# Attention in a gated cross-attention block: three-bank rings for scores and for tiles, narrow products back to back, the division turned on VectorE, the batch loop written out

## The chip, the cores and the metric

The kernel runs on one core of a Trainium2 chip (its five engines: TensorE, here PE for its matmuls and PEld for its weight loads; VectorE, DVE; ScalarE, ACT; GpSimd, POOL; SyncE, SP, which only issues DMAs). The metric is the device time of one launch in microseconds, as the median of several runs.

## The reference, cut to what matters

```python
# x, ctx: (4, 1024, 512); 16 heads of 32; D_K = 32
def attn(q, k, v):
    qh, kh, vh = proj(q, w_q, b_q), proj(k, w_k, b_k), proj(v, w_v, b_v)
    scores = einsum('bhsd,bhtd->bhst', qh, kh) / sqrt(D_K)
    out = einsum('bhst,bhtd->bhsd', softmax(scores, axis=-1), vh)
    return merge_heads(out) @ w_o.T + b_o
x = x + tanh(g_xattn) * attn(layernorm(x), ctx, ctx)
x = x + tanh(g_ffn) * ffn(layernorm(x))      # 512 -> 2048 -> 512, a piecewise linear GELU on a grid
```

Only the attention changes. Its softmax subtracts each query row's maximum, so the kernel has to know the maxima before it can take exponentials.

## The kernel before, in words

There are three passes. **The projections** (`project_pass`) make Q, K and V for 4096 tokens in 8 chunks of 512, 12 tiles a chunk (4 of K, 4 of V, 4 of Q), each tile 12 accumulating matmuls into one of `PBANKS` = 4 PSUM banks; ACT rounds a tile to its high part, DVE takes the rest (L471) and so frees the bank. **The attention** (`attend_pass`) is where the change lies. **Merge and feed-forward** passes follow and are untouched.

Attention works on groups of four heads. A *half* is one group with 512 of a batch's 1024 queries: 8 halves a batch, 32 in all. A half has 8 *steps* (one for each 128 keys), so there are 256 steps. The PE program writes a step out by hand, in `step` (L816):

- `scores` (L770): transposed scores for the exponentials, keys on the partitions, 98 rows deep. Rows 96 and 97 of the operand hold the negated row maxima as a high and a low part, so the product comes out with the maximum already taken off. Four matmuls of 512 columns a step, two to a double bank; ACT takes the exponentials of 1024 columns at once (L696).
- `scores_for_max` (L189): untransposed scores, queries on the partitions, 96 rows deep, only there so that DVE can reduce them to maxima (L200). 32 such tiles a half, four a step, eight tiles (two steps) ahead of a whole half. They go through a ring of two banks, so tile n waits until DVE has read tile n-2.
- `weigh_v` (L786): the weighted V, four heads side by side, each in 32 columns of the array, for the step before.
- `weigh_ones` (L811): the softmax denominators in the same narrow form, half the columns in each of two steps, from sums over two steps that POOL makes (L660).

These last two are the *narrow* products; L770 and L189 are the *wide* ones. The order in a step before is: two scores, tile, two scores, tile, V product, tile, denominators, tile.

When a half's 32 tiles are reduced, DVE makes `mneg`, PE transposes it into a tile bank (L194), DVE splits it into `m_hi` and `m_lo` (L210, L212), and SP copies both as single rows of 512 values per head into `qs` (`put_rows`, L175), for which the half's first score waits (`rows_in`, L767). The denominators of a half are copied out by ACT (L706), inverted by DVE in eight reciprocals of 64 columns, one a step (L732), and POOL multiplies (L665).

Order and queues: every engine runs its own written-out list; the first three batches are one loop body (`Fori`) run three times, the fourth is a second copy of it. SP's list has, for each half, the store of a finished half, the two row copies, and after every second half eleven bulk loads for the next batch (nine of Q and K, one of V, some 4 MB).

Of the kernel before, what the change touches and what calls it, by code (L numbers as in the profile page):

```python
# [29 lines left out]
P = 128  # L30
# [62 lines left out]
PS = 4  # L93
ONES_LAG = 4
N2 = NT // 2
QK_LOADS = 3 * (SB + 1)

# [6 lines left out]
class Lead:  # L104
# [4 lines left out]
    def __init__(self, nc, ctx, q_hi, q_lo, k_hi, k_lo, v_in):  # L109
# [9 lines left out]
        self.m_hi = m.sb("m_hi", [GH * QT, P], F32R)  # L119
        self.m_lo = m.sb("m_lo", [GH * QT, P], F32R)  # L120
        self.sm_ps = [m.ps(f"sm{i}") for i in range(2)]
# [8 lines left out]
        self.mT_done = m.sem("mT_done")  # L130
        self.m_hi_done = m.sem("m_hi_done")
        self.m_lo_done = m.sem("m_lo_done")
        self.rows_in = m.sem("rows_in")
# [7 lines left out]
        self.inv_done = m.sem("inv_done")  # L141
        self.o_done = m.sem("o_done")
# [28 lines left out]
    def put_rows(self, sp, b, h):  # L171
        g, half = place(h)
        sp.wait_ge(self.m_lo_done, HALVES * b + h + 1)
        for r, src in ((0, self.m_hi), (1, self.m_lo)):
            sp.dma_start(words(self.qs[g][STACK + r:STACK + r + 1, half]), words(src[:])).then_inc(self.rows_in, DMA)  # L175

    def scores_for_max(self, pe, b, n):
# [7 lines left out]
        if i == 1 and not (isinstance(b, int) and HALVES * b + h == 0):  # L185
            pe.wait_ge(self.m_lo_done, HALVES * b + h)
        if not (isinstance(b, int) and BTILES * b + n < 2):
            pe.wait_ge(self.sm_read, BTILES * b + n - 1)
        nc.tensor.matmul(self.sm_ps[n % 2][:], self.qs[g][0:STACK, half, j, st * P:(st + 1) * P],  # L189
                         self.ks[g][0:STACK, j, th * NT:(th + 1) * NT], start=True, stop=True).then_inc(self.sm_done, 1)  # L190

    def turn_maxima(self, pe, b, h):
        pe.wait_ge(self.mneg_done, HALVES * b + h + 1)
        self.nc.tensor.transpose(self.sm_ps[1][0:GH * QT, 0:P], self.mneg[:], self.ident[:]).then_inc(self.mT_done, 1)  # L194

    def maxima(self, dve, b, n):
# [3 lines left out]
        nc.vector.tensor_reduce(self.mx2[h % 2][:, i // SB, i % SB:i % SB + 1], self.sm_ps[n % 2][:],  # L200
# [5 lines left out]
    def split_maxima(self, dve, b, h):  # L206
        nc = self.nc
        n = HALVES * b + h + 1
        dve.wait_ge(self.mT_done, n)
        nc.vector.tensor_copy(self.m_hi[:], self.sm_ps[1][0:GH * QT, 0:P]).then_inc(self.m_hi_done, 1)  # L210
        dve.wait_ge(self.m_hi_done, n)
        nc.vector.tensor_tensor(self.m_lo[:], self.sm_ps[1][0:GH * QT, 0:P], self.m_hi[:].bitcast(F32),  # L212
                                ALU.subtract).then_inc(self.m_lo_done, 1)
# [1418 lines left out]
```

## Time and profile before

| | us |
|---|---|
| median of 3 runs | 2077.77 (2074.88 to 2079.16) |
| the profiled execution's own time | 2075.48 |
| its span, first to last instruction | 2073.7 |
| projections end, attention's first score | 303.6 |
| last matmul of attention's 256 steps ends | about 1300 |
| first load of the merge pass | 1308.2 |

How to read it: in the rows further on, `A.AA B.BB ENGINE Lnnn` is start, length, engine and line; `xN` is how many instructions were merged; `[t <-X]` is the time for which the engine was idle before it and what released it. A matmul whose weights could not be loaded ahead shows 0.50 us in place of 0.39. The granted clock is 1.00 at 2.4 GHz and 0.50 at 1.2 GHz.

### The profile page before, as it was taken

The page shows a single profiled execution, that of the slowest core. Times are in us where ns is not written, and L with a number is a line of the kernel's source. Part 1 is how long each engine was busy: PE and PEld are TensorE (multiplying, and loading weights), DVE is VectorE, ACT ScalarE, POOL GpSimd, SP SyncE. Part 2 cuts the span into 40 slices and gives each one's busy share as a digit, 9 for nine tenths or more (in the row PEclk, how much of TensorE's full clock was granted, in tenths as well). Part 3 has the DMA queues.
Part 4 walks back from the last instruction along what each step waited for, and adds up shares of the span by engine and source line. Part 5 has one row for each costly group of instructions (what it writes and reads, how often), then busy time and mean ns, then how long its engine had stood idle before and what let it go on. Part 6 is the DMA issues. An engine that isn't in the chain of part 4 may idle for free. (4 is left out here: it accounts for less than half of the span.)

```text
span 2073.7 us, 31961 instructions
## 1 busy us (share of the span) xinstructions
PE 1986.0 (96%) x10594; PEld 1251.4 (60%) x10594; DVE 1559.7 (75%) x2595; ACT 1059.5 (51%) x1398; POOL 976.0 (47%) x405
## 2 busy tenths in 40 slices
PE   7999999999999999999999999687899999999997
PEld 6888874444444444444444444465688888888886
DVE  6455657787767787777877875587779888888876
ACT  3232225555545555455555556355656556557554
POOL 1000007566656666566666667587234334334332
PEclk9999999999999999999999999899899999999999
DMA  6749367033303333123333000797101101101110
GB/s 248 262 163 317 139 200 157 7 83 83 78 24 66 83 83 80 37 56 78 83 82 78 12 12 12 237 339 270 67 1 62 61 0 61 61 3 57 62 41 22
DMA packets 117718, 200.20 MB, mean 97 GB/s; under 512 B 7632, under 2 KB 41424, under 8 KB 117584
## 3 DMA queue, kind: packets, MB, share of 16 engines
q1 hardware_dynamic: 117584, 198.48, 33.2%
q8 instruction: 76, 1.25, 0.3%
q14 instruction: 58, 0.48, 0.1%
HBM read 122.43 MB, written 75.50 MB: 95 GB/s over the span
## 5 line engine op out<-in xcount | busy, mean ns | idle before, releaser
L200 DVE TENSOR_REDUCE att_mx<-att_sm 128x1 f32<-128x512 f32 x1024 | 670.9, 675 | 206.4 <-PE att_sm L189 206.1
L660 POOL TENSOR_TENSOR att_psum<-att_probs 128x2048 f32<-128x2048 f32 x127 | 582.2, 4584 | 404.4 <-PE att_den L811 351.5
L696 ACT ACTIVATE att_probs<-att_st 128x1024 f32<-128x1024 f32 x512 | 497.4, 1022 | 428.0 <-PE att_st L770 367.2
L189 PE MATMUL att_sm<-att_ks,att_qs 96*128 96x512 f32 x1024 | 453.0, 449 | 5.7 <-DVE att_mx L200 5.4
L1375 POOL TENSOR_TENSOR ffn_a<-ffn_a,ffn_v 128x512 f32<-128x512 f32 x128 | 219.9, 1718 | 385.0 <-DVE ffn_v L1396 385.0
L189 PEld LDWEIGHTS att_sm<-att_ks,att_qs 96*128 96x128 f32 x1024 | 190.0, 188 | 343.1 <-DVE att_mx L200 221.1
L770 PE MATMUL att_st<-att_qs,att_ks 98*128 98x512 f32 x1024 | 324.5, 400 | 6.8 <-issue 4.5
L786 PE MATMUL att_o<-att_probs,att_vg 128*32 128x512 f32 x2048 | 276.6, 612 | 0.1
L770 PEld LDWEIGHTS att_st<-att_qs,att_ks 98*128 98x128 f32 x1024 | 194.8, 191 | 45.0 <-issue 11.0
L1318 ACT ACTIVATE ffn_g<-ffn_v,ffn_lower_bias 128x512 f32<-128x512 f32 x128 | 93.1, 728 | 233.9 <-DVE ffn_v L1396 233.9
L1529 PE MATMUL ffn_h<-ffn_x_hi,wf_hi 128*128 128x512 f32 x512 | 205.2, 401 | 4.3 <-DVE ffn_x_lo L1450 4.3
L1545 PE MATMUL ffn_acc<-wf_lo,ffn_y 128*128 128x512 f32 x512 | 203.1, 397 | 0.0
L1545 PE MATMUL ffn_acc<-wf_hi,ffn_y 128*128 128x512 f32 x512 | 202.4, 395 | 0.0
L1529 PE MATMUL ffn_h<-ffn_x_lo,wf_hi 128*128 128x512 f32 x512 | 202.3, 395 | 0.0
L1529 PE MATMUL ffn_h<-ffn_x_hi,wf_lo 128*128 128x512 f32 x512 | 201.7, 394 | 0.0
L811 PE MATMUL att_den<-att_psum,att_ones 128*32 128x256 f32 x2032 | 162.4, 392 | 0.0
L732 DVE RECIPROCAL att_den<-att_den 128x64 f32<-128x64 f32 x256 | 136.2, 538 | 27.3 <-ACT att_den L706 22.3
L1406 DVE TENSOR_TENSOR ffn_g<-ffn_g 128x512 f32<-128x512 f32 x128 | 104.9, 819 | 64.7 <-ACT ffn_g L1319 64.7
L378 POOL TENSOR_TENSOR prj_rstd<-prj_mv,prj_eps_half 128x4 f32<-128x4 f32 x8 | 1.6, 201 | 246.4 <-DVE prj_mv L454 246.4
L1529 PEld LDWEIGHTS ffn_h<-ffn_x_hi,wf_hi 128*128 128x128 f32 x512 | 97.2, 190 | 27.0 <-DVE ffn_x_lo L1450 4.4
L1529 PEld LDWEIGHTS ffn_h<-ffn_x_lo,wf_hi 128*128 128x128 f32 x512 | 96.7, 189 | 24.9
L1529 PEld LDWEIGHTS ffn_h<-ffn_x_hi,wf_lo 128*128 128x128 f32 x512 | 96.7, 189 | 22.6
(135 smaller groups left out, 2699.2 us busy)
## 6 DMA issues: line engine op xcount, KB each, us to landing
att_qs<-q_hi SPq DMA_DIRECT2D x64, 256.0 KB, 9.9
att_ks<-k_hi SPq DMA_DIRECT2D x32, 512.0 KB, 9.8
prj_ct<-in_ctxT SPq DMA_DIRECT2D x8, 1024.0 KB, 9.6
prj_xt<-in_x SPq DMA_DIRECT2D x8, 1024.0 KB, 11.8
k_hi<-prj_kh SPq DMA_DIRECT2D x8, 1024.0 KB, 5.0
k_lo<-prj_kl SPq DMA_DIRECT2D x8, 1024.0 KB, 7.1
v<-prj_vt SPq DMA_DIRECT2D x8, 1024.0 KB, 4.4
att_qs<-q_lo SPq DMA_DIRECT2D x32, 256.0 KB, 8.3
```

Of the source, the lines that this page charges most:

```text
L189: nc.tensor.matmul(self.sm_ps[n % 2][:], self.qs[g][0:STACK, half, j, st * P:(st + 1) * P], self.ks[g][0:STACK, j, th * NT:(th + 1) * NT], ...
L200: nc.vector.tensor_reduce(self.mx2[h % 2][:, i // SB, i % SB:i % SB + 1], self.sm_ps[n % 2][:], AX_X, ALU.max).then_inc(self.sm_read, 1)
L660: nc.gpsimd.tensor_tensor(psum[q % 2][:], probs[:, slot], probs[:, slot + 1], ALU.add).then_inc(sum_done, 1)
L696: nc.scalar.activation(probs[:, s % PS, 2 * p:2 * p + 2], st_ps[p][:], ACT.Exp, scale=SCALE).then_inc(exp_done, 1)
L732: ins = nc.vector.reciprocal(den[h % 2][:, e * E8:(e + 1) * E8], den[h % 2][:, e * E8:(e + 1) * E8])
L770: mm = nc.tensor.matmul(st_ps[p][:, j % 2], ks[g][0:MROWS, j, kt * P:(kt + 1) * P], qs[g][0:MROWS, half, j], start=True, stop=True)
L786: mm = nc.tensor.matmul(o_ps[j * DH:(j + 1) * DH], vg[g][:, kt, j * DH:(j + 1) * DH], probs[:, s % PS, j], start=(kt == 0), stop=(kt == KT ...
L811: mm = nc.tensor.matmul(den_ps[j * DH:(j + 1) * DH, cols], ones[:], psum[q % 2][:, j, cols], start=first and part == 0, stop=last and part ...
L1375: nc.gpsimd.tensor_tensor(a[:, b], a[:, b], v[:, b], ALU.subtract).then_inc(f_done, 1)
L1406: nc.vector.tensor_tensor(g1[:, b], g1[:, b], g0[:, b], ALU.subtract).then_inc(d_done, 1)
L1529: mm = nc.tensor.matmul(h_ps[s % HB][:], lhsT, rhs, start=(j == 0), stop=(j == len(products) - 1))
L1545: mm = nc.tensor.matmul(acc[t][:], lhsT, rhs, start=(f == 0 and j == 0), stop=(f == KF - 1 and j == len(products) - 1))
```

## The change

1. `scores_for_max` has a ring of three banks in place of two; `scores` a ring of three single banks in place of two double ones, so each of a step's four scores has its own wait and its own exponential of 512 columns. The projections give up a bank: `PBANKS` goes from 4 to 3.
2. The order of a step becomes score, tile, four times over, then the V product, then the denominators.
3. The maxima are turned on DVE: `mneg` is split into high and low parts as it lies, and one 32x32-block transpose makes rows, which four DMAs of 32 pieces of 32 values put in place. The PE transpose and its waits go.
4. The denominators are turned by a DVE transpose out of PSUM (which frees the bank), one reciprocal takes 16 columns in place of 512, and a second transpose spreads the result. ACT's copy and the eight reciprocals go.
5. The batch loops are written out four times on every engine.

```diff
-PBANKS = 4
+PBANKS = 3
+RING = 3
+SCORES = GH * KT
+def back(i):
+    return RING if i >= RING else i + 1 + (SCORES - 1 - i) % RING
@@ put_rows
-        sp.wait_ge(self.m_lo_done, HALVES * b + h + 1)
-        for r, src in ((0, self.m_hi), (1, self.m_lo)):
-            sp.dma_start(words(self.qs[g][STACK + r:STACK + r + 1, half]), words(src[:])).then_inc(self.rows_in, DMA)
+        sp.wait_ge(self.m_turned, HALVES * b + h + 1)
+        for w in range(P // DH):
+            sp.dma_start(words(self.qs[g][STACK:MROWS, half]).rearrange("r j (s u) -> r (j s) u", u=P)[:, :, w * DH:(w + 1) * DH],
+                         self.m_rows[w * DH:(w + 1) * DH]).then_inc(self.rows_in, DMA)
@@ scores_for_max
-            pe.wait_ge(self.sm_read, BTILES * b + n - 1)
-        nc.tensor.matmul(self.sm_ps[n % 2][:], ...
+            pe.wait_ge(self.sm_read, BTILES * b + n - back(i) + 1)
+        nc.tensor.matmul(self.sm_ps[i % RING][:], ...
@@ turn_maxima, now on DVE
+        dve.wait_ge(self.mneg_done, n)
+        nc.vector.tensor_copy(self.m_parts[:, 0], self.mneg[:]).then_inc(self.m_hi_done, 1)
+        dve.wait_ge(self.m_hi_done, n)
+        nc.vector.tensor_tensor(self.m_parts[:, 1], self.mneg[:], words(self.m_parts[:, 0]), ALU.subtract).then_inc(self.m_lo_done, 1)
+        dve.wait_ge(self.m_lo_done, n)
+            dve.wait_ge(self.rows_in, P // DH * DMA * (n - 1))
+        nc.vector.transpose(self.m_rows[:], words(self.m_parts[:]).rearrange("p r c -> p (r c)")).then_inc(self.m_turned, 1)
@@ ACT
-                for p in range(2):
-                    nc.scalar.activation(probs[:, s % PS, 2 * p:2 * p + 2], st_ps[p][:], ACT.Exp, ...
+                for j in range(GH):
+                    nc.scalar.activation(probs[:, s % PS, j], st_ps[(GH * s + j) % SCORES % RING][:], ACT.Exp, ...
-                nc.scalar.copy(den[h % 2][:], den_ps[:]).then_inc(den_read, 1)
@@ DVE, the division of half h
-                ins = nc.vector.reciprocal(den[h % 2][:, e * E8:(e + 1) * E8], den[h % 2][:, e * E8:(e + 1) * E8])
+            def spread(b, h):
+                nc.vector.transpose(den[h % 2][:], den_ps[:]).then_inc(den_read, 1)
+            def invert(b, h):
+                nc.vector.reciprocal(inv[:], den[h % 2][:].rearrange("p (c w) -> p c w", w=DH)[:, :, 0:1]).then_inc(inv_short, 1)
+            def gather(b, h):
+                nc.vector.transpose(den[h % 2][:].rearrange("p (c w) -> p c w", w=DH),
+                                    inv[:].broadcast_to([P, NT // DH, DH])).then_inc(inv_done, 1)
+            DIVIDE = {(0, 0): spread, (0, 2): invert, (1, 2): gather}
@@ PE, a step
-                if exists(b, s, BSTEPS):
-                    scores(b, s, 0)
-                    for n in tiles[0:1]:
-                        lead.scores_for_max(pe, b, n)
-                    scores(b, s, 1)
-                    if turn:
-                        lead.turn_maxima(pe, b, s // KT + 1)
+                for j in range(GH):
+                    if exists(b, s, BSTEPS):
+                        scores(b, s, j)
+                    for n in tiles[j:j + 1]:
+                        lead.scores_for_max(pe, b, n)
                 if s >= 1 and exists(b, s - 1, BSTEPS):
                     weigh_v(b, s - 1)
-                for n in tiles[1:3] if turn else tiles[2:3]:
-                    lead.scores_for_max(pe, b, n)
                 if s >= ONES_LAG:
                     weigh_ones(b, (s - ONES_LAG) // 2, s % 2)
-                for n in tiles[3:4]:
-                    lead.scores_for_max(pe, b, n)
@@ every engine
-            with pe.Fori(0, BATCH - 1) as b:
+            for b in range(BATCH):
```

In `DIVIDE`, (0, 0) means ahead of the first reduce of the half's twelfth step, (0, 2) ahead of the third, and (1, 2) ahead of the third of the step after. `turn_maxima` stands right behind the reduce of tile 31.

## Rows read from the trace of the kernel before

**Rows 1.** Page, part 1: busy us of each engine, share of span, instructions.

```profile
PE 1986.0 (96%) x10594; PEld 1251.4 (60%) x10594; DVE 1559.7 (75%) x2595; ACT 1059.5 (51%) x1398; POOL 976.0 (47%) x405
```

**Rows 2.** Stretch 700:800: PE, PEld, DVE, ACT, POOL busy (x); clock; DMA; GB/s.

```profile
700.00:800.00 100.00, 100.00 (x628) 45.37 (x628) 79.58 (x140) 53.78 (x58) 64.62 (x18) 1.00 0.21 49
```

**Rows 3.** Groups by line, 500 to 1200 us: busy, mean ns | idle before.

```profile
L200 DVE TENSOR_REDUCE att_mx<-att_sm 128x1 f32<-128x512 f32 x711 | 464.8, 674 | 148.0 <-PE att_sm L189 147.9
L660 POOL TENSOR_TENSOR att_psum<-att_probs 128x2048 f32<-128x2048 f32 x89 | 408.0, 4585 | 266.4 <-PE att_den L811 266.4
L696 ACT ACTIVATE att_probs<-att_st 128x1024 f32<-128x1024 f32 x356 | 345.7, 1022 | 308.8 <-PE att_st L770 257.3 <-POOL att_psum L660 51.2
...
L732 DVE RECIPROCAL att_den<-att_den 128x64 f32<-128x64 f32 x178 | 96.4, 542 | 5.0 <-issue 5.0
...
L212 DVE TENSOR_TENSOR att_m_lo<-att_sm,att_m_hi 16x128 fp32r<-16x128 f32 x22 | 6.1, 278 | 0.8
```

**Rows 4.** Timeline of PE, one step of eight wide matmuls (start, length, line).

```profile
703.18 0.63 PE L770 MATMUL att_st<-att_qs,att_ks 98*128 98x512 f32 x2
...
703.88 0.62 PE L770 MATMUL att_st<-att_qs,att_ks 98*128 98x512 f32 x2
...
704.67 1.06 PE L786 MATMUL att_o<-att_probs,att_vg 128*32 128x512 f32 x8
705.67 0.50 PE L189 MATMUL att_sm<-att_ks,att_qs 96*128 96x512 f32 x1
706.10 0.64 PE L811 MATMUL att_den<-att_psum,att_ones 128*32 128x256 f32 x8
706.67 0.50 PE L189 MATMUL att_sm<-att_ks,att_qs 96*128 96x512 f32 x1
707.01 0.63 PE L770 MATMUL att_st<-att_qs,att_ks 98*128 98x512 f32 x2
```

**Rows 5.** Timeline of PE near attention's end: steps without score tiles.

```profile
1287.19 1.06 PE L786 MATMUL att_o<-att_probs,att_vg 128*32 128x512 f32 x8
1288.07 0.61 PE L811 MATMUL att_den<-att_psum,att_ones 128*32 128x256 f32 x8
1288.62 1.20 PE L770 MATMUL att_st<-att_qs,att_ks 98*128 98x512 f32 x4
1289.74 1.06 PE L786 MATMUL att_o<-att_probs,att_vg 128*32 128x512 f32 x8
```

**Rows 6.** PE timeline: V product, step 9; loop's end; V product, step 246.

```profile
342.88 1.06 PE L786 MATMUL att_o<-att_probs,att_vg 128*32 128x512 f32 x8
...
570.98 0.72 PE L770 MATMUL att_st<-att_qs,att_ks 98*128 98x512 f32 x2 [2.33 <-issue]
...
1271.87 1.07 PE L786 MATMUL att_o<-att_probs,att_vg 128*32 128x512 f32 x8
```

**Rows 7.** DVE timeline: a reduce behind a lone matmul; three in a row.

```profile
706.21 0.69 DVE L200 TENSOR_REDUCE att_mx<-att_sm 128x1 f32<-128x512 f32 x1 [0.54 <-PE att_sm L189]
...
861.04 1.92 DVE L200 TENSOR_REDUCE att_mx<-att_sm 128x1 f32<-128x512 f32 x3
```

**Rows 8.** DVE and ACT timeline, projections: Q tiles 0, 1 and 3.

```profile
149.39 1.38 DVE L471 SCALAR_TENSOR_TENSOR prj_ql<-prj_pj,prj_bqk,prj_qh 128x512 fp32r<-128x512 f32 x2
...
154.36 0.69 ACT L400 ACTIVATE prj_qh<-prj_pj,prj_bqk 128x512 fp32r<-128x512 f32 x1 [2.06 <-PE prj_pj L521]
```

**Rows 9.** Timeline of PE: the first score of the second half.

```profile
335.93 0.73 PE L770 MATMUL att_st<-att_qs,att_ks 98*128 98x512 f32 x2 [2.29 <-DMA att_qs<-att_m_lo]
```

**Rows 10.** The line of the row copies: issue ns, then time to landing.

```profile
L175 SPq DMA_DIRECT2D att_qs<-att_m_lo x32: 577/583/592, 286.3 to 1273.1; - x32
...
DMA to landing us min/median/max: 1.8/1.8/7.3
```

**Rows 11.** Timeline: the last denominator copied, the last product.

```profile
1300.20 0.59 ACT L706 COPY att_den<-att_den 128x512 f32<-128x512 f32 x1 [1.99 <-PE att_den L799]
...
1304.39 1.26 POOL L665 TENSOR_TENSOR att_o_fin<-att_o_raw,att_den 128x512 f32<-128x512 f32 x1 [6.43 <-DVE att_den L732]
```

More of the change, by code:

```diff
@@ L581, in attend_pass @@
         den = [m.sb(f"den{i}", [P, NT]) for i in range(2)]
+        inv = m.sb("inv", [P, NT // DH, 1])
         o_fin = [m.sb(f"o_fin{i}", [P, NT]) for i in range(2)]
-        st_ps = [ctx.enter_context(nc.psum_tensor(f"att_st{i}", [P, 2, NT], F32)) for i in range(2)]
+        st_ps = [m.ps(f"st{i}") for i in range(RING)]
         o_ps = m.ps("o")
@@ L598, in attend_pass @@
         inv_done = lead.inv_done
+        inv_short = lead.inv_short
         o_done = lead.o_done
@@ L645, in _ @@
             lead.put_rows(sp, 0, 2)
-            with sp.Fori(0, BATCH - 1) as b:
-                batch(b, True)
-            batch(BATCH - 1, False)
-            sp.wait_ge(rows_in, 2 * DMA * HALVES * BATCH)
+            for b in range(BATCH):
+                batch(b, b < BATCH - 1)
+            sp.wait_ge(rows_in, P // DH * DMA * HALVES * BATCH)
             for i in range(2):
@@ L682, in _ @@
                     pool.wait_ge(rows_set, q + 1)
-            with pool.Fori(0, BATCH - 1) as b:
+            for b in range(BATCH):
                 batch(b)
-            batch(BATCH - 1)
         @block.scalar
@@ L746, in step, with scores @@
                         lead.maxima(dve, b, n)
+                        if n % MTILES == MTILES - 1:
+                            lead.turn_maxima(dve, b, n // MTILES)
             for s in range(BEFORE):
                 step(0, s)
-            with dve.Fori(0, BATCH - 1) as b:
+            for b in range(BATCH):
                 for s in range(BEFORE, BSTEPS + BEFORE):
                     step(b, s)
-            for s in range(BEFORE, BSTEPS + BEFORE):
-                step(BATCH - 1, s)
         @block.tensor
         def _(pe):
-            def scores(b, s, p):
+            def scores(b, s, j):
                 h, kt = divmod(s, KT)
                 g, half = place(h)
-                if isinstance(b, int) and b == 0 and s < BSTEPS and s % (SB * KT) == 0 and p == 0:
+                i = GH * kt + j
+                first = isinstance(b, int) and b == 0
+                if first and s < BSTEPS and s % (SB * KT) == 0 and j == 0:
                     pe.wait_ge(rows_set, 2 + g)
-                if isinstance(b, int) and b == 0 and s == 0 and p == 1:
+                if first and s == 0 and j == 2:
                     pe.wait_ge(pj_free, over - 2)
-                if kt == 0 and p == 0:
-                    pe.wait_ge(rows_in, 2 * DMA * (HALVES * b + h + 1))
-                pe.wait_ge(exp_done, 2 * BSTEPS * b + 2 * s + p + 1)
-                for j in (2 * p, 2 * p + 1):
-                    mm = nc.tensor.matmul(st_ps[p][:, j % 2], ks[g][0:MROWS, j, kt * P:(kt + 1) * P],
-                                          qs[g][0:MROWS, half, j], start=True, stop=True)
-                mm.then_inc(st_done, 1)
+                if i == 0:
+                    pe.wait_ge(rows_in, P // DH * DMA * (HALVES * b + h + 1))
+                if not (first and GH * s + j < RING):
+                    pe.wait_ge(exp_done, GH * (BSTEPS * b + s) + j - back(i) + 1)
+                nc.tensor.matmul(st_ps[i % RING][:], ks[g][0:MROWS, j, kt * P:(kt + 1) * P],
+                                 qs[g][0:MROWS, half, j], start=True, stop=True).then_inc(st_done, 1)
             def weigh_v(b, s):
```

82 lines of the change are left out of this document (29 added, 53 removed).

## The prediction

> **What bounds the kernel now.** I read the page's busy shares first: PE is busy 96% of the span, DVE 75%, the rest about half [rows 1]. In 100 us of attention PE shows no gap, DVE is busy 80%, ACT 54%, POOL 63%, and the granted clock is 1.00 [rows 2]. A busy matmul row proves little, as ends are modelled, so the next view is the groups by line: what each engine needs for a piece of work [rows 3]. The list of waits would put most idle time of the weight loader to DVE's reduces. The timeline contradicts it: the tile behind the V product wants a bank whose reduce ended before the V product began, and the gap from V product to tile is 1.00 us (704.67 to 705.67) in every step. So I take starts of PE as the measure. One step, from 703.18 to 707.01, is 3.83 us [rows 4]: three wide matmuls in 0.70 (0.233 each), three more and the turn to narrow 0.79, V product to tile 1.00, that lone tile to the denominators 0.43, denominators to tile 0.57, that lone tile to the next score 0.34. What the reader is to see: a wide matmul among wide ones costs 0.235, and each of the two lone tiles behind a narrow product costs 0.43 and 0.34, since its weights aren't loaded ahead and the array changes form twice.
>
> **The steady step after.** The trace holds the new order almost complete. Near attention's end no tiles are left, and a step is V product, denominators, four scores: 1287.19, 1288.07, 1288.62, 1289.74 [rows 5]. V product to denominators is 0.88 there, denominators to score 0.55, a whole step 2.55. The change makes every step this one with four more wide matmuls in the run: 2.55 + 4 x 0.235 = 3.49. Built from pieces instead: first wide 0.34, six at 0.235, turn to narrow 0.32 (0.79 less two wides), 0.88, 0.55: 3.50. I take 3.49.
>
> **How many steps.** From the V product of step 9 (342.88) to that of step 246 (1271.87) are 237 intervals and 929.0 us [rows 6], 3.92 each: 237 x 3.83 = 907.7, and 21.3 us over. About 17 of these lie where the loop turns back: [rows 6] has one such place, PE idle 2.33 at 570.98 for nothing but issue; DVE has a like gap 35 us later, and the same pair stands near 822 and 860. The rest is the step after each turn of the maxima. After: 236 x 3.49 + 2.55 (step 246 has no tile in either kernel) = 826.2. **Gain 102.8 us**, about 85 from the step and 17 from the loops. The price of written-out code, bounded: nothing, as in the fourth batch, already written out, where no such gap stands, up to one 2.33 gap per batch more than now; I take nothing, with 5 us kept for the range.
>
> **Whether the other engines keep up.** DVE: a reduce costs 0.61 in a row (1.92 for three with a first of 0.69), and starts 0.54 behind a lone matmul's start [rows 7]. In the new step, counted from the first score's start: tile 0 starts at 0.34, ends at 0.74, and is read from 0.77 to 1.46. Tile 3 wants that bank: its weights load at 1.52. **That margin, 0.06 us, is the tightest of the whole change.** The four reduces end at 3.3, the next tile comes at 4.26 (3.49 + 0.77): 0.96 us of slack a step.
> Into it go the new DVE works. The turn of the maxima: a reduce, a copy, a subtract and a transpose of 32 columns or fewer, at most 0.28 each (L212) [rows 3], 0.9 once a half, fits. The two transposes of 512 columns have no row. Nearest is a pass over the same 128x512 out of PSUM, L200 with 0.67; the far end is the reciprocal's 0.54 for 64 columns, 8.5 ns a column, or 4.3 us [rows 3]. Below L200's price I see none, as the columns are as many. I take 0.69, since a transpose reads and writes each element once. The first starts as the denominators end, 0.07 into the step, and ends at 0.8: a delay of 0.05 once a half. The second, behind tile 1, may be 1.4 long before it holds PE. The reciprocal of 16 columns is 16 x 8.5 = 0.14. The Trainium skill's "VectorE: DVE Perf Modes", in its section on the three transpose paths, gives 311 ns for a 128x128 bf16 block transpose. Four times that, an estimate, is 1.24 us; the first transpose would then hold PE for some 0.5 us a half, and the sum would be 16 us worse than by the row.
> ACT: four exponentials of 512 for two of 1024. A copy of 512 took 0.59 [rows 11] and 1024 take 1.02 [rows 3], so 4 x 0.59 = 2.4 for 2.0 a step, plus 0.59 a half, of 3.49. The fourth score waits for the first exponential, which ends near 1.2, and loads at 1.28: just met; I keep 0.03 a step for the range. POOL: 4.59 for two steps and 1.28 a half [rows 3, 11] are 2.45 a step. Its waits come as before, counted in steps.
>
> **The rows' way.** Before, two copies at 0.58 of issue and 1.8 to land [rows 10]. After, four of 32 pieces of 128 bytes. Maxima are ready 0.65 into step 6 of a half and wanted at step 8, 6.3 us on. Issue 4 x 0.58 = 2.3, landing 1.8: 2.2 us to spare; SP has one store ahead of them, done before. The piece's price is bounded by 1.8 and by the 7.3 that a copy behind bulk loads took [rows 10]; I take 1.8, as the queue is empty by then (bulk loads last some 20 us of 56). Nothing, at this price.
>
> **Start.** The second half's first score came late, behind a row copy held up by bulk loads (PE idle 2.29) [rows 9]. Those loads leave the queue when they do, so eight faster steps mostly wait: gain 1 us, between 0 and 3.
> **Projections with three banks.** In the chunk's worst place DVE frees Q tiles 0 and 1 by 150.8 after its norm work, tile 3 is complete at 154.36, hence started by 151.4 at 2.75 a tile [rows 8]. It wants tile 0's bank, free since 150.1. The cover is 1.3 us; gone, it would cost up to 1 us a chunk. I take nothing.
> **End.** From ACT's last denominator copy (1300.20) to POOL's last product (1304.39) are 4.19 [rows 11]; two transposes and a short reciprocal are 1.6: gain 2.6.
>
> **Sum.** 102.8 + 1 + 2.6 = 106.4 off the profiled execution's 2075.5 (span 2073.7): 1969.1. The median shown is 2.3 above that execution, so I say 1970 for the median.
>
> **Rivals.**
> *DVE paces the ring.* If reduces or hand-offs are 0.2 longer than I read, tile 3 waits 0.14 in each of 236 steps: 33 us, 2003. For it: the 0.06 margin. Against: 0.69 is the length of a lone reduce, and it is the very case. 14%.
> *Nothing won between the narrow products.* Their gap could stay 1.00 where other wides surround them: 0.12 x 236 = 28, 1998. Against: 0.88 each time at attention's end [rows 5]. 4%.
> *Rows land late.* The Trainium skill's "DMA: Bandwidth & Descriptors", Specifications, asks for 512 bytes or more a transfer and has smaller ones read, modified and written. As a mechanism here: landing in 7.3 instead of 1.8 leaves 5.5 - 2.2 = 3.3 us of PE idle at each of 30 halves, 99 us and a lower clock behind them: about 2070. The trace has only 512-byte pieces for rows. 4%.
> *Slower: the block transposes run at the reciprocal's rate.* At T us each, the first holds tile 3 by T - 0.7, the second the tile after next by T - 1.4. A half gains 8 x 0.34 = 2.8, so the point is T = 2.4. At 4.3 a half loses 6.5, 30 halves 195 less 106: about 2164. For it: no row shows DVE transposing 32-bit elements. Against: a reciprocal is the one DVE group in [rows 3] above 1.4 ns a column. 4%.
> *The change doesn't do what it says* (a wait left that keeps tiles and scores in lockstep, so only loops and end are won, 2055): 2%.
>
> **Numbers.** My forecast has 72%. Its own range is 1962 to 1985: 0.03 less a step below; above, 0.03 a step for the fourth score (7) and 8 for loops or the start. The range of 8 in 10 goes on to the ring's case: 1958 to 2004. A measurement tells 0.2%, 4 us. Faster 0.95, same 0.01, slower 0.04.
>
> **What would show it.** Starts of V products 3.49 apart in all batches, denominators 0.88 behind them; no issue gap near the batch ends; the step's last tile not waiting for DVE; two DVE transposes near 0.7; rows landed before step 8. Wrong it would be by PE idle before the fourth tile or the fourth score in every step, or before a half's first score.

## The result and the profile after

The changed kernel takes **2162.05 us** (median of 4 runs, 2161.68 to 2164.61), the kernel before 2076.44 beside it: ratio 1.0413, 95% interval 1.0395 to 1.0432. It is 4.1% slower where 1970, 5% faster, had been forecast. The profiled execution took 2161.68, its span is 2159.4.

I read the same views in the same order. First the busy shares of the page and 100 us of attention (columns as in [rows 1, 2]).

```profile
PE 1961.1 (91%) x10562; PEld 1294.1 (60%) x10562; DVE 1595.0 (74%) x2467; ACT 1074.2 (50%) x1878; POOL 974.6 (45%) x405
```
```profile
700.00:800.00 100.00, 88.22 (x559) 45.33 (x558) 75.01 (x114) 50.42 (x98) 57.42 (x15) 0.90 0.38 80
```

PE, which had no gap in this stretch, now has 12 us of them, and the granted clock is 0.90. DVE's share fell too, from 80 to 75, so DVE is not simply overloaded. What PE waits for stands in the list of waits (us in total, times, longest): once a half it waits for a reduce of the maxima, almost 4 us long.

```profile
PE att_sm L200 <- DVE att_mx L207: 118.6, 31, 4.1
```

Why a reduce came late shows in the groups by line, 500 to 1200 us (columns as in [rows 3]):

```profile
L207 DVE TENSOR_REDUCE att_mx<-att_sm 128x1 f32<-128x512 f32 x659 | 409.9, 679 | 162.2 <-PE att_sm L200 162.2
L668 POOL TENSOR_TENSOR att_psum<-att_probs 128x2048 f32<-128x2048 f32 x82 | 375.5, 4579 | 302.4 <-PE att_den L815 302.4
...
L218 DVE CAST att_m_parts<-att_mneg 128x16 fp32r<-128x16 f32 x20 | 82.8, 4140 | 0.7
...
L738 DVE STREAM_TRANSPOSE att_den<-att_inv 128x512 f32<-128x512 f32 x20 | 14.0, 702 | 0.0
...
L734 DVE RECIPROCAL att_inv<-att_den 128x16 f32<-128x16 f32 x20 | 4.9, 244 | 0.0
L224 DVE STREAM_TRANSPOSE att_m_rows<-att_m_parts 128x32 f32<-128x32 f32 x20 | 4.2, 212 | 0.7
...
L220 DVE TENSOR_TENSOR att_m_parts<-att_mneg,att_m_parts 128x16 fp32r<-128x16 f32 x20 | 3.5, 176 | 0.7
```

One line stands out: L218, a copy of **16 columns**, takes 4140 ns, six times a reduce of 512. The large transposes, which I had feared, take 0.70. The timeline around one turn of the maxima (start, length, engine, line) says what those 4 us are.

```profile
699.71 4.54 POOL L668 TENSOR_TENSOR att_psum<-att_probs 128x2048 f32<-128x2048 f32 x1 [1.16 <-PE att_den L815]
...
699.91 0.19 DVE L211 TENSOR_REDUCE att_mneg<-att_mx 128x16 f32<-128x32 f32 x1
...
700.13 4.14 DVE L218 CAST att_m_parts<-att_mneg 128x16 fp32r<-128x16 f32 x1
...
701.04 0.39 PE L776 MATMUL att_st<-att_qs,att_ks 98*128 98x512 f32 x1
704.31 0.18 DVE L220 TENSOR_TENSOR att_m_parts<-att_mneg,att_m_parts 128x16 fp32r<-128x16 f32 x1
...
704.66 2.44 DVE L207 TENSOR_REDUCE att_mx<-att_sm 128x1 f32<-128x512 f32 x4
...
705.36 0.80 PE L200 MATMUL att_sm<-att_ks,att_qs 96*128 96x512 f32 x1 [3.93 <-DVE att_mx L207]
706.09 1.94 PE L790 MATMUL att_o<-att_probs,att_vg 128*32 128x512 f32 x8
...
711.25 1.07 PE L790 MATMUL att_o<-att_probs,att_vg 128*32 128x512 f32 x8
...
712.14 0.61 PE L815 MATMUL att_den<-att_psum,att_ones 128*32 128x256 f32 x8
...
714.76 1.07 PE L790 MATMUL att_o<-att_probs,att_vg 128*32 128x512 f32 x8
```

POOL's pair sum runs from 699.71 to 704.25. The copy is dispatched at 700.13 and ends at 704.27, with it. Meanwhile the ring's three banks hold tiles that nobody has read, so PE runs dry at 701.43 and sits for 3.93 us; then it works at the lower clock for a while (granted clock 0.50 from 705.4 to 709.2; the V product takes 1.94 instead of 1.06). The step that begins at 711.25 is back at 3.50 (711.25 to 714.76), with denominators 0.89 behind the V product. Starts of V products read, in every half from the fourth to the thirtieth: six steps of 3.50, one of 7.99, one of 5.16. That is 34.15 a half, 30.8 before, and 28.0 with eight steps of 3.50, against 27.9 by the forecast: **4.49 + 1.66 = 6.15 us lost in a half**.

In 30 of the 32 halves the copy starts 0.29 to 0.44 us behind the start of a pair sum, and in all 30 it ends 0.03 behind its end. In the other two it does not wait. All 32 of each instruction (ns, min/median/max) and the one half where the other one waits:

```profile
L218 DVE CAST att_m_parts<-att_mneg x32: 175/4143/4274, 282.2 to 1348.7; 128x16 fp32r<-128x16 f32 x32
L220 DVE TENSOR_TENSOR att_m_parts<-att_mneg,att_m_parts x32: 174/176/4509, 282.4 to 1352.9; 128x16 fp32r<-128x16 f32 x32
```
```profile
325.45 0.18 DVE L218 CAST att_m_parts<-att_mneg 128x16 fp32r<-128x16 f32 x1
325.61 4.53 POOL L668 TENSOR_TENSOR att_psum<-att_probs 128x2048 f32<-128x2048 f32 x1 [2.90 <-PE att_den L815]
325.66 4.51 DVE L220 TENSOR_TENSOR att_m_parts<-att_mneg,att_m_parts 128x16 fp32r<-128x16 f32 x1
```

The copy came 0.16 us ahead of the pair sum and took 0.18; the subtract came 0.05 behind its start and took 4.51. So it isn't the instruction's own length. **Theory (port):** a DVE copy from SBUF to SBUF, or a DVE instruction with two SBUF operands, waits for a POOL instruction that is under way, until that ends. **Rivals:** the sheer DVE work at that place; the copy being slow by its form (the rounding cast); the place of the turn, so that any DVE work there is slow and holds the ring.

The Trainium skill states such a rule in "SBUF — State Buffer", section "Who interferes with whom": DVE's second pair of SBUF ports is shared with GpSimd as an exclusive lock, held for the whole instruction of whoever comes first; copies and casts can take it, instructions with two SBUF inputs need it against a GpSimd instruction that reads SBUF, and a reduce never does. By that rule the trace agrees: 4.14 for the copy, 4.51 for the subtract, 0.19 for the reduce L211, all beside one pair sum.

Two smaller things in the timeline. At attention's end, without tiles, a step is 3.04 (1372.47 to 1375.51), not 2.55 as in [rows 5], since the fourth score's bank is free only when the first exponential is done:

```profile
1372.47 1.07 PE L790 MATMUL att_o<-att_probs,att_vg 128*32 128x512 f32 x8
1373.35 0.61 PE L815 MATMUL att_den<-att_psum,att_ones 128*32 128x256 f32 x8
1373.90 0.96 PE L776 MATMUL att_st<-att_qs,att_ks 98*128 98x512 f32 x3
1375.08 0.49 PE L776 MATMUL att_st<-att_qs,att_ks 98*128 98x512 f32 x1 [0.22 <-ACT att_probs L704]
1375.51 1.06 PE L790 MATMUL att_o<-att_probs,att_vg 128*32 128x512 f32 x8
```

And POOL's last product starts at 1388.51, 1.99 behind PE's last denominators (1386.52); before it was 4.26 (1300.13 to 1304.39 [rows 11]). Near the old loop's ends no issue gap is left.

### The profile page after: what moved, and what is told of

It is laid out like the page before. It is cut to its first block and busy times, and to the rows that moved or that the text cites. A ratio compares the mean times of both kernels' runs of the same rounds, so it can differ in the third digit from the quotient of the medians.

```text
span 2159.4 us, 29370 instructions
## 1 busy us (share of the span) xinstructions
PE 1961.1 (91%) x10562; PEld 1294.1 (60%) x10562; DVE 1595.0 (74%) x2467; ACT 1074.2 (50%) x1878; POOL 974.6 (45%) x405
## 5 line engine op out<-in xcount | busy, mean ns | idle before, releaser
L207 DVE TENSOR_REDUCE att_mx<-att_sm 128x1 f32<-128x512 f32 x1024 | 638.5, 679 | 235.9 <-PE att_sm L200 235.9
L704 ACT ACTIVATE att_probs<-att_st 128x512 f32<-128x512 f32 x1024 | 530.8, 601 | 507.9 <-PE att_st L776 507.9
L200 PE MATMUL att_sm<-att_ks,att_qs 96*128 96x512 f32 x1024 | 419.1, 411 | 118.6 <-DVE att_mx L207 118.6
L776 PE MATMUL att_st<-att_qs,att_ks 98*128 98x512 f32 x1024 | 439.3, 432 | 5.2 <-DMA att_qs<-att_m_rows 2.9
L200 PEld LDWEIGHTS att_sm<-att_ks,att_qs 96*128 96x128 f32 x1024 | 201.5, 197 | 166.7 <-DVE att_mx L207 133.4
L790 PE MATMUL att_o<-att_probs,att_vg 128*32 128x512 f32 x2048 | 299.7, 660 | 0.0
L776 PEld LDWEIGHTS att_st<-att_qs,att_ks 98*128 98x128 f32 x1024 | 199.2, 195 | 162.7 <-issue 112.2
L815 PEld LDWEIGHTS att_den<-att_psum,att_ones 128*32 128x32 f32 x2032 | 70.2, 118 | 173.7 <-issue 173.5
L815 PE MATMUL att_den<-att_psum,att_ones 128*32 128x256 f32 x2032 | 170.2, 410 | 0.0
L218 DVE CAST att_m_parts<-att_mneg 128x16 fp32r<-128x16 f32 x32 | 124.7, 3898 | 1.1
```

The source lines that it names most:

```text
L200: nc.tensor.matmul(self.sm_ps[i % RING][:], self.qs[g][0:STACK, half, j, st * P:(st + 1) * P], self.ks[g][0:STACK, j, th * NT:(th + 1) * N ...
L218: nc.vector.tensor_copy(self.m_parts[:, 0], self.mneg[:]).then_inc(self.m_hi_done, 1)
L704: nc.scalar.activation(probs[:, s % PS, j], st_ps[(GH * s + j) % SCORES % RING][:], ACT.Exp, scale=SCALE).then_inc(exp_done, 1)
L776: nc.tensor.matmul(st_ps[i % RING][:], ks[g][0:MROWS, j, kt * P:(kt + 1) * P], qs[g][0:MROWS, half, j], start=True, stop=True).then_inc(st ...
L790: mm = nc.tensor.matmul(o_ps[j * DH:(j + 1) * DH], vg[g][:, kt, j * DH:(j + 1) * DH], probs[:, s % PS, j], start=(kt == 0), stop=(kt == KT ...
L815: mm = nc.tensor.matmul(den_ps[j * DH:(j + 1) * DH, cols], ones[:], psum[q % 2][:, j, cols], start=first and part == 0, stop=last and part ...
```

## The experiments

The line numbers of a changed kernel are its own. Ratios are to the kernel before, run beside each. Experiments 1 to 4, 5 to 8 and 9 to 12 ran on three chips, on which the kernel before took 2077.08, 2073.88 and 2074.46; a difference of medians between two of these groups is uncertain by some 3 us.

**1. The two suspects moved to POOL.** The copy and the subtract of the maxima run on POOL, ahead of a pair sum, where they can't meet one; DVE keeps the reduce and the transpose, one reduce later. Nothing else changes.

```diff
@@ turn_maxima, DVE
-        dve.wait_ge(self.mneg_done, n)
-        nc.vector.tensor_copy(self.m_parts[:, 0], self.mneg[:])
-        dve.wait_ge(self.m_hi_done, n)
-        nc.vector.tensor_tensor(self.m_parts[:, 1], ...
@@ split_maxima, POOL, ahead of the pair sum
+        pool.wait_ge(self.mneg_done, n)
+        nc.gpsimd.tensor_copy(self.m_parts[:, 0], self.mneg[:])
+        pool.wait_ge(self.m_hi_done, n)
+        nc.gpsimd.tensor_tensor(self.m_parts[:, 1], ...
@@ DVE, place of turn_maxima
-                        if n % MTILES == MTILES - 1:
+                        if n % MTILES == 0:
```

> The changed kernel, with the copy and the subtract of the maxima moved from DVE to POOL, ahead of the pair sum that stood in their way; DVE's transpose of the rows follows one reduce later. Theory, a port: DVE's copy (and, if that one gets through, the subtract of two SBUF operands) can't run while POOL reads SBUF, and each time waits for the end of a 4.58 us pair sum; POOL can't be in its own way. Then the 8.0 and 5.16 us steps of each half become 3.50, 31 times some 6.15 us go, and the time is about 1972 (1966 to 1982). Rival, a slow operation: turning the maxima on 128 partitions is long in itself, on any engine; then POOL's two take over 3 us and the time stays over 2100. Rival, the rows: four small DMAs are what the steps wait for; then nothing changes, 2162.

Measured: **1981.26** (1979.94 to 1982.38), ratio 0.9539 [0.9523, 0.9555], 181 us below the changed kernel. Every steady step is 3.50; PE is busy throughout. Groups by line, 500 to 1200, and one stretch:

```profile
L231 POOL TENSOR_TENSOR att_m_parts<-att_mneg,att_m_parts 128x16 fp32r<-128x16 f32 x25 | 5.6, 222 | 2.0
...
L229 POOL CAST att_m_parts<-att_mneg 128x16 fp32r<-128x16 f32 x25 | 4.9, 198 | 40.4 <-DVE att_mneg L211 40.4
```
```profile
700.00:800.00 100.00, 100.00 (x688) 53.39 (x680) 75.61 (x130) 61.45 (x119) 71.69 (x24) 1.00 0.39 83
```

So two instructions of 0.2 us made the whole difference, and the rest of the change comes within 12 us of the forecast. A part of that distance shows in the timeline of PE at the first score of the second half:

```profile
337.21 0.80 PE L794 MATMUL att_st<-att_qs,att_ks 98*128 98x512 f32 x1 [4.67 <-DMA att_qs<-att_m_rows]
```

**2. The same work, issued earlier.** Tiles run one further ahead, so the turn falls 0.5 to 0.7 us earlier, ahead of the pair sum's start. All DVE work stays.

```diff
-AHEAD = 2 * PER
+AHEAD = 2 * PER + 1
```

> The changed kernel with one number different: the tiles run nine ahead in place of eight, so a half's last tile is the third of a step and the turn of the maxima falls about 0.7 us before POOL's pair sum starts in place of 0.4 behind it. Operations, engines and their number are the same. Theory, a port: copy and subtract take 0.2 each as POOL is idle then, no step is over 4, time about 1973 (1967 to 1985). Rival, a slow operation, and rival, rows late: the copy still takes 4.1 us, or PE still waits, and the time is 2162 within 5.

Measured: **1999.84**, ratio 0.9630 [0.9614, 0.9646], 162 less than the changed kernel but above the range expected. The copy is 174 ns in the median of 32; the slowest, 4546, is the only one that came behind the start of a pair sum, by 0.07 us (1187.02 behind 1186.95). The same instructions in nearly the same place, without the stall: sheer work and the cast's form are out. One step a half stays long, 4.03 or 3.97, 30 times some 0.5.

**3. The high part by a reduce.** The copy is replaced by a second reduce of the maxima that writes in the rounded type; the subtract stays.

```diff
-        nc.vector.tensor_copy(self.m_parts[:, 0], self.mneg[:])
+        nc.vector.tensor_reduce(self.m_parts[:, 0], self.mx2[h % 2][:], AX_X, ALU.max, negate=True)
```

> The changed kernel with the high part written by a second reduce from mx2 in place of the copy; the subtract stays, with its two operands in SBUF. Theory, a port that both a copy and an operation with two SBUF operands need: the reduce takes 0.2, the subtract now waits for POOL, 4 us, and the time stays within 10 of 2162. Rival, only the copy's fast mode needs the port: the subtract takes 0.18 and the time is about 1972.

Measured: **2163.15**, ratio 1.0415 [1.0398, 1.0432], the changed kernel's time again. Both instructions, ns, min/median/max:

```profile
L218 DVE TENSOR_REDUCE att_m_parts<-att_mx x32: 185/186/189, 283.6 to 1350.6; 128x16 fp32r<-128x32 f32 x32
```
```profile
L220 DVE TENSOR_TENSOR att_m_parts<-att_mneg,att_m_parts x32: 178/3921/4517, 283.8 to 1350.8; 128x16 fp32r<-128x16 f32 x32
```

A reduce beside the pair sum never waits, though it writes what the copy wrote and stands where the copy stood, so the place alone isn't the cause either; the stall goes over whole to the subtract, whose two operands both lie in SBUF. In the kernel before one operand of that subtract lay in PSUM, and it took 278 [rows 3].

**4. One such copy in the kernel before.** A copy of the 16 columns per half to a buffer that nothing reads.

```diff
@@ split_maxima of the kernel before
+        dve.wait_ge(self.mneg_done, n)
+        nc.vector.tensor_copy(self.m_extra[:], self.mneg[:])
         dve.wait_ge(self.mT_done, n)
```

> The kernel before, with one DVE copy of 16 columns from SBUF to SBUF added per half, ahead of the split, its result unused. Theory, a port: POOL's pair sum starts some 1.2 us ahead of that place (706.93 against 708.2) and ends at 711.5, so each copy takes about 3 us, the tiles behind it are late by 2 to 3 us, and 31 of them cost 60 to 130 us with the lower clock behind each: 2140 to 2200. Rival, a copy is cheap (0.17 in the projections) and only the new order makes it dear: 2076 to 2085.

Measured: **2217.03**, ratio 1.0687 [1.0669, 1.0706], 140 us more (2077.08 beside it) for 32 copies, more than was expected. The timeline, start and length:

```profile
504.77 4.55 POOL L663 TENSOR_TENSOR att_psum<-att_probs 128x2048 f32<-128x2048 f32 x1 [1.81 <-PE att_den L814]
...
506.48 2.87 DVE L211 CAST att_m_extra<-att_mneg 128x16 fp32r<-128x16 f32 x1
```

Dispatched 1.71 into the sum, the copy ends 0.03 behind it. It costs each half about 4.5 us, more than its own 2.87, because PE then waits for the turn behind it and runs on at the lower clock.

What the kernel before did with the same values is the counterpart. Its copy reads PSUM, its subtract has one operand in PSUM, and both run in the middle of a pair sum (timeline of the kernel before):

```profile
706.93 4.57 POOL L660 TENSOR_TENSOR att_psum<-att_probs 128x2048 f32<-128x2048 f32 x1 [1.82 <-PE att_den L811]
...
708.64 0.27 DVE L210 CAST att_m_hi<-att_sm 16x128 fp32r<-16x128 f32 x1
...
708.94 0.28 DVE L212 TENSOR_TENSOR att_m_lo<-att_sm,att_m_hi 16x128 fp32r<-16x128 f32 x1
```

In 31 of the 32 halves both start inside a POOL addition, and neither ever takes more than 0.28. So it is the place of the operands, and not the copy or the subtract as such, that decides.

**5. Is the 4.03 step of experiment 2 DVE's load?** There, one large transpose (L738) is moved a step later.

```diff
-            DIVIDE = {(0, 0): spread, (0, 2): invert, (1, 2): gather}
+            DIVIDE = {(0, 0): spread, (0, 2): invert, (2, 2): gather}
```

> e2_tile_earlier with the second transpose of the division (gather) one step later. In e2 the copy took 0.17 again, but the step that holds both the gather (0.70) and the turn of the maxima (0.83) was 4.0 us in place of 3.5. Theory, the port plus a full step on DVE: apart, both steps are 3.50 and e2's 2000 falls by 31 x 0.5 to about 1984 (1978 to 1990). Rival: the 0.5 us come from the turn's place among the tiles, not from DVE's load of that step; then it stays at 2000.

Measured: **1994.25**, ratio 0.9618 [0.9602, 0.9634]; the steps of 4.03 and 3.97 stay. My theory of DVE's load fell, and what is left is the rival, the tile's place in the ring. A half has 32 tiles, two more than a multiple of 3, so the first two tiles of each half go to the banks used only two tiles before (`back` is 2 for both). Run one tile further ahead, the first of these is the last tile of its step, right before the V product, and waits for a reduce in the timeline of PE. No run takes this wait away alone, so the reading rests on the trace:

```profile
499.49 0.47 PE L200 MATMUL att_sm<-att_ks,att_qs 96*128 96x512 f32 x1 [0.30 <-DVE att_mx L207]
```

Of the 5.6 us that this kernel is faster than experiment 2 (on another chip), 4.5 are the one late copy there, in the last half (steps of 6.35 and 4.27 for 3.04 each), which has gone here: its copy comes ahead of the pair sum.

**6. The loops put back** in experiment 5's kernel.

```diff
-            for b in range(BATCH):
+            with pe.Fori(0, BATCH - 1) as b:
```

The same on the other four engines, with the fourth batch behind the loop.

> e5_gather_later with the batch loops back: three batches as one loop body run three times, the fourth written out, as in the kernel before. Theory: two turns of the loop stop PE for issue and starve it of DVE's reduces some 35 us on, about 17 us in all with the low clock behind, as before: 17 us (10 to 22) above e5. Rival: the loops' gaps hide behind other waits and written-out code gains nothing: within 4 us of e5.

Measured: **2008.94**, ratio 0.9691 [0.9674, 0.9708], 14.7 more than experiment 5. The gaps, in the timeline of PE:

```profile
554.94 0.70 PE L782 MATMUL att_st<-att_qs,att_ks 98*128 98x512 f32 x1 [4.67 <-issue]
...
790.43 0.67 PE L782 MATMUL att_st<-att_qs,att_ks 98*128 98x512 f32 x1 [4.61 <-issue]
```

PE's gap grew from 2.33 [rows 6] (and 2.19 at the second turn) to 4.6, so the two turns back are worth 9.3 on PE alone. The Trainium skill's "Runtime: NRT & Kernel Launch", section "Instruction fetch mechanics", has a taken branch to a page outside the current window wait for a fetch before the engine goes on; the trace shows idle time with nothing but issue at just these places.

**7. The narrow products apart again** in experiment 1's kernel, everything else kept: V product, tile, denominators, tile.

```diff
                 for j in range(GH):
                     if exists(b, s, BSTEPS):
                         scores(b, s, j)
-                    for n in tiles[j:j + 1]:
+                    for n in tiles[j:j + 1] if j < 2 else []:
@@ behind the V product
+                for n in tiles[2:3]:
+                    lead.scores_for_max(pe, b, n)
@@ behind the denominators
+                for n in tiles[3:4]:
+                    lead.scores_for_max(pe, b, n)
```

> e1_pool_split with the third tile again between the V product and the denominators and the fourth behind the denominators; scores still single, in rings of three. Theory: a lone wide matmul between narrow products costs 0.43 and 0.34 in place of 0.235 each, and each narrow product its own way out of the narrow form: the step is 3.83 again in place of 3.50, 237 x 0.33 = 78 us above e1's 1981: 2059 (2050 to 2068). Rival: it is the three banks, not the order, that made the step short: within 10 of e1.

Measured: **2073.57** (10 runs), ratio 0.9996 [0.9987, 1.0006]: no difference from the kernel before that can be measured, and above what was expected. The step is 3.85, and one in each half is 4.18. A long one, from 700.90 to 705.08 (704.17 stands 0.47 behind the matmul before it, where 0.235 is usual):

```profile
700.90 1.07 PE L808 MATMUL att_o<-att_probs,att_vg 128*32 128x512 f32 x8
701.89 0.50 PE L200 MATMUL att_sm<-att_ks,att_qs 96*128 96x512 f32 x1
702.33 0.64 PE L833 MATMUL att_den<-att_psum,att_ones 128*32 128x256 f32 x8
702.89 0.50 PE L200 MATMUL att_sm<-att_ks,att_qs 96*128 96x512 f32 x1
...
704.17 0.50 PE L200 MATMUL att_sm<-att_ks,att_qs 96*128 96x512 f32 x1
```

V product to tile 0.99, tile to denominators 0.44: [rows 4] again. The order of the step is worth **92 us** (95 by the two ratios).

**8 and 9. The late rows at the start** (the 4.67 of experiment 1). Experiment 8 puts the second half's row copies ahead of the third group's bulk loads; experiment 9 the third half's as well.

```diff
@@ experiments 8 and 9
+            lead.put_rows(sp, 0, 1)
             lead.load_qk(sp, 0, 2)
             lead.load_v(sp, 0, 2)
-            lead.put_rows(sp, 0, 1)
@@ experiment 9 alone
+            lead.put_rows(sp, 0, 2)
             lead.load_qk(sp, 0, 3)
             lead.load_v(sp, 0, 3)
-            lead.put_rows(sp, 0, 2)
```

> e1_pool_split with SP's first row copy of the second half issued ahead of the bulk loads of the third group (the loads then start some 13 us later). Theory: in e1 PE waits 4.7 us at step 8 for rows queued behind 4 MB of loads and loses 2.9 us more to the low clock; with the rows first they land in 2 to 3 us and some 7 us go: 1974 (1970 to 1978), if the third group's loads still land before their first tile (step 22, 50 us on). Rival: the copies' 32 pieces of 128 bytes are slow in themselves: no change.

> e1_pool_split with the row copies of the second and of the third half both ahead of a bulk load each (e8 moved only the first; there PE gained 7.7 us at step 8 and then stood 5.6 us at step 16, whose rows were now behind the last group's loads). Theory, the queue behind the bulk loads: both waits go, step 8 to 240 runs at 3.50, and the time is 8 us under e1's 1981: 1973 (1969 to 1977). Rival: the first bulk loads come too late for their own tiles and a wait appears near step 22: 1980 or more.

Measured for 8: **1984.16**, ratio 0.9569 [0.9553, 0.9585], no gain over experiment 1. The ninth V product starts 7.7 us earlier (338.00 for 345.69), and then the next rows are late: one interval of 10.73 with PE idle 5.55. PE starts again at 367.58; the bulk loads ahead of those rows land until 369.0.

Measured for 9: **1975.47** (5 runs, 1974.51 to 1976.13), ratio 0.9520 [0.9507, 0.9533], the fastest kernel of the study. Ninth V product at 337.51, no wait for a DMA on PE between 300 and 400 us, one interval of 5.04 (PE waits 1.3 for an exponential there).

**10. The pair sum in quarters**, in the changed kernel as it was: four additions of 512 columns for one of 2048, so that POOL's single instruction is short and the work the same.

```diff
-                nc.gpsimd.tensor_tensor(psum[q % 2][:], probs[:, slot], probs[:, slot + 1], ALU.add).then_inc(sum_done, 1)
+                for j in range(GH):
+                    mm = nc.gpsimd.tensor_tensor(psum[q % 2][:, j], probs[:, slot, j], probs[:, slot + 1, j], ALU.add)
+                mm.then_inc(sum_done, 1)
```

> The changed kernel (copy and subtract on DVE again, at their old place) with POOL's pair sum of 2048 columns written as four of 512. Theory, a port held for one whole POOL instruction at a time: the copy waits only for the quarter that is under way, 0.2 to 1.2 us in place of 4.14, the subtract at most one more quarter, so a half loses 0 to 2.5 us in place of 6.15 and the time is 1980 to 2060. Rival, DVE must wait until POOL has no work at all: the copy still takes some 4 us and the time is near 2162.

Measured: **2060.95**, ratio 0.9931 [0.9915, 0.9948], 101 us less than the changed kernel, just above what was expected. The timeline of one turn:

```profile
759.67 4.98 POOL L669 TENSOR_TENSOR att_psum<-att_probs 128x512 f32<-128x512 f32 x4 [0.73 <-PE att_den L817]
...
760.10 0.89 DVE L218 CAST att_m_parts<-att_mneg 128x16 fp32r<-128x16 f32 x1
...
761.02 1.20 DVE L220 TENSOR_TENSOR att_m_parts<-att_mneg,att_m_parts 128x16 fp32r<-128x16 f32 x1
...
763.10 0.50 PE L200 MATMUL att_sm<-att_ks,att_qs 96*128 96x512 f32 x1 [1.71 <-DVE att_mx L207]
```

The copy waits for the end of the first addition (near 760.95), the subtract, dispatched at 761.02 with the second one under way, for the end of that. So the wait is for one **instruction** of POOL, not for POOL to be free; and a pair of suspects pays twice. DVE's list is that of the changed kernel, so its place and its load explain none of the 101 us.

**11. A ring of two banks for the tiles** in experiment 1's kernel, order and all else kept.

```diff
-            pe.wait_ge(self.sm_read, BTILES * b + n - back(i) + 1)
-        nc.tensor.matmul(self.sm_ps[i % RING][:],
+            pe.wait_ge(self.sm_read, BTILES * b + n - 1)
+        nc.tensor.matmul(self.sm_ps[i % 2][:],
```

> e1_pool_split with the tiles in a ring of two banks in place of three (the third is left unused), the order of the step as in the changed kernel. Theory: the third tile's weights load at 1.05 us into the step and its bank is read only at 1.46, the fourth's at 1.93 against 2.07, so the step grows by some 0.55 us to 4.05 and the time to 1981 + 237 x 0.55 = 2111 (2085 to 2130), slower than the kernel before. Rival: DVE keeps pace with two banks too and the third bought nothing: within 10 of 1981.

Measured: **2094.38**, ratio 1.0096 [1.0080, 1.0113], 113 more than experiment 1. Each step is 3.97 and one a half 4.06. The list of waits has PE's weight loads waiting for reduces in about two tiles a step:

```profile
PEld att_sm L200 <- DVE att_mx L207: 206.0, 495, 1.7
```

Without the third bank the new order is slower than the old one. (The scores' ring of three was not tried by itself.)

**12. The division as before** in experiment 1's kernel: ACT copies the denominators, DVE inverts 64 columns a step.

```diff
-            DIVIDE = {(0, 0): spread, (0, 2): invert, (1, 2): gather}
@@ DVE, eight a half, one ahead of each step's first reduce
+                ins = nc.vector.reciprocal(den[h % 2][:, e * E8:(e + 1) * E8], den[h % 2][:, e * E8:(e + 1) * E8])
@@ ACT
+                nc.scalar.copy(den[h % 2][:], den_ps[:]).then_inc(den_read, 1)
```

> e1_pool_split with the division of the kernel before: ACT's copy of the denominators, eight DVE reciprocals of 64 columns, one ahead of the first reduce of each step. Theory: DVE has 0.96 us of slack between a step's last reduce and the next tile, the 0.54 us fits, and the two transposes bought only the end: 2 to 4 us above e1's 1981 (1979 to 1988). Rival: the reciprocals delay the first reduce, PE waits at the fourth tile each step, and the time is over 2000.

Measured: **1991.99**, ratio 0.9600 [0.9585, 0.9615], 10.7 more than experiment 1, beyond what I had expected. Some 2 us are the end. The other 8 are one step of 3.76 in each half, in which the first reciprocal waits for ACT's copy and the reduces queue behind it:

```profile
778.69 0.55 DVE L753 RECIPROCAL att_den<-att_den 128x64 f32<-128x64 f32 x1 [1.00 <-ACT att_den L730]
...
779.16 2.42 DVE L207 TENSOR_REDUCE att_mx<-att_sm 128x1 f32<-128x512 f32 x4
...
779.84 0.19 PEld L200 LDWEIGHTS att_sm<-att_ks,att_qs 96*128 96x128 f32 x1 [0.43 <-DVE att_mx L207]
```

Thirty halves at 0.27 are 8.

## Why the prediction was wrong

**The step that failed** is the turn of the maxima on DVE: "a reduce, a copy, a subtract and a transpose of 32 columns or fewer, at most 0.28 each (L212) [rows 3], 0.9 once a half, fits". Reduce and transpose took 0.19 and 0.21. The copy took 4.14. The price was read from L212 [rows 3], an instruction on as many elements with one operand in **PSUM**; in the new code the source of the copy and both operands of the subtract lie in SBUF, and POOL, 65% busy with instructions of 4.59 [rows 2, 3], is at work when they come. I had priced the pair by its size and not by where its operands lie. Experiments 1, 2, 3, 4 and 10 show the cause from five sides: what holds DVE is a POOL instruction under way, and only where the operands lie in SBUF. That it is a port that is held, no run here shows; the name comes from the rule cited above. No rival in the prediction had it; the one that foresaw slower had the large transposes as its mechanism, and they took 0.717 and 0.702 for my 0.69, so it was wrong although its 2164 lies near the time: that nearness is luck. Three slips of the working changed nothing: four instructions of 0.28 are 1.1 and not 0.9 (without the wait they took 0.75), L212, 278 ns for 128 columns, is also above 1.4 ns a column, and POOL's share in [rows 2] is 65%, not 63%.

**The sum, term by term.** The forecast for the profiled execution was 1969.1, and it took 2161.7, so 192.6 are missing.
- V product of step 9 to that of step 246: 826.2 forecast, 343.41 to 1349.69 = 1006.3 measured, 180.1 more; 29 stalls of 6.15 are 178. In experiment 1 the same stretch took 345.69 to 1174.11 = 828.4: the step of 3.49 (measured 3.50), the loops' gain and the count of steps were right.
- Start: gain of 1 forecast, loss of 0.5 measured (343.41 for 342.88), and 2.8 in experiment 1, where the stall doesn't cover it. The bulk loads do not leave when they did, as I had it, but 1.1 us later, and 1.5 in experiment 1 (313.49 and 313.86 for 312.40). In experiment 1 the last of them ahead of the rows lands 1.4 later (336.62 for 335.23), and the half's first score comes 1.3 later (337.21 for 335.93 [rows 9]). The rest goes to PE's lower clock behind the longer idle time, with wide matmuls 0.43 apart at a granted clock of 0.50. With the order of SP's list in experiment 9 the ninth V product starts 8.2 earlier than in experiment 1. (A group of bulk loads is ten, nine of Q and K and one of V, not eleven.)
- After step 246: taken as unchanged. It was 28.3 from that V product to PE's last matmul before (1271.87 to 1300.13), 32.3 in experiment 1, 36.8 in the changed kernel. Four of it are the fourth score's wait for an exponential, which [rows 5] couldn't show, with its double banks; I had seen "just met" for the steady step, where tiles cover it, and not looked at the steps without tiles. The other 4.5 are one last stall: the last half's rows come late behind the held copy (PE idle 2.94 at 1357.18).
- End: 2.6 forecast, 2.3 measured (1.99 for 4.26).
- These make 180.1 + 1.5 + 8.6 + 0.3 = 190.5 of the 192.6. The last 2.1 lie outside attention: from POOL's last product to the span's end are 770.9 for 769.3, and the time outside the span is 2.3 for 1.8. Why, no run shows.

**A second step failed**, a small one that the start hides: nothing was taken for the projections with three banks. The cover of 1.3 us was read from a later chunk [rows 8]. In the first chunk the fourth tile has to wait until DVE has freed the bank of the first, once:

```profile
24.38 0.50 PE L529 MATMUL prj_pj<-prj_c_hi,prj_w_hi 128*128 128x512 f32 x1 [1.47 <-DVE prj_kl L479]
```

That chunk takes 39.0 us for 36.6, the others change by 0.2 at most, and attention's first score comes at 305.80 for 303.61. With four banks (the kernel before, experiment 4) it comes at 303.5 to 303.6, in the twelve other traces, all with three, at 305.3 to 307.1. The bulk loads follow it, so they leave late too; no run puts the fourth bank back alone.

**What held.** The 0.06 us of margin at the fourth tile: in experiment 1 every steady step is 3.50 and PE is busy in all of 700 to 800, so DVE doesn't pace the ring. Narrow products adjacent, 0.88 and 0.55: measured 0.89 and 0.54. In experiment 1 rows land before step 8 in every half but the second, so small pieces cost nothing there. A large transpose out of PSUM took 0.717 (L729), near the 0.69 taken from L200. The estimate of 1.24, which I had worked out from the Trainium skill's "VectorE: DVE Perf Modes", section "The three transpose paths", is not what the trace shows; here the row was the better guide. The short reciprocal was 0.244, not 0.14, and hid.

**Where the gain would have come from**, each part taken out singly: order of the step 92 (experiment 7), third tile bank 113 (11), written-out loops 14.7 (6), division 10.7 (12). They aren't to be added: the first two are each worth that much only beside the other, and with one of them taken out nothing of the 96 us by which experiment 1 beats the kernel before is left. The division's 10.7 is 12.7 by the two ratios.

## What to carry to other kernels

Price a small DVE instruction by where its operands lie and by what POOL runs beside it, not by its columns: out of PSUM 0.28, from SBUF to SBUF 0.17 alone and up to 4.5 beside a POOL instruction of 4.6. If a copy or a two-operand instruction on SBUF must stand in a queue that feeds PE, put it on POOL between its own instructions, read it out of PSUM, or place it ahead of POOL's start; short POOL instructions only lessen the wait. And when a ring is deepened, check its tightest place both with the other stream beside it and without, and how often its length divides the round.

## What the runs showed of the hardware that was not expected

- A DVE copy of 16 columns from SBUF to SBUF takes 0.174 us alone and up to 4.55 beside a POOL addition of two SBUF operands; a subtract of DVE with two SBUF operands is held likewise (0.176 alone, up to 4.52). A reduce (0.19), a reciprocal (0.243 to 0.254) and a 32x32-block transpose from SBUF to SBUF (0.701 to 0.712) are not, in 32 cases each, of which 30 or 31 began inside a POOL addition. Nor are a copy out of PSUM (0.267 to 0.278) and a subtract with one operand in PSUM (0.278 to 0.279), of which 31 of 32 each did, in the kernel before.
- POOL is not slowed: its pair sum is 4.58 with the stalls and 4.59 without.
- A short wait of an engine beside PE costs more than itself: of the 6.15 us a half, only 3.93 are idle time; the rest is work behind it, much of it at a granted clock of 0.50.
- A gap at a loop's turn back isn't a constant: 2.33 and 2.19 on PE in the kernel before, 4.67 and 4.61 in the reordered one.
